# A four-layer attention and MLP kernel: engine loops written out, and a new order in the first batch's preparation

## The chip, the cores and the metric

One core of one Trainium2 chip runs the whole program. The metric is device microseconds of one execution. A core has TensorE (PE: matmuls; PEld: its weight loads), VectorE (DVE), ScalarE (ACT), GpSimd (POOL) and SyncE (SP), which only issues DMA transfers here. Each engine runs its own instruction stream in order, and the streams meet at semaphores.

## What is computed

Four layers in a row, each with a residual and a layer norm, on x of 8 batches x 1024 positions x 128 features, float32. The change lies mostly in the first layer, an attention of 16 heads of 8 features, computed over key blocks of 64 with a running maximum:

```python
def body(carry, kv):
    out, m, l = carry
    K_blk, V_blk = kv
    scores = jnp.einsum('bhqd,bhkd->bhqk', Q, K_blk) * SCALE
    M_ij = scores.max(axis=-1, keepdims=True)
    m_new = jnp.maximum(m, M_ij)
    corr = jnp.exp(m - m_new)
    exp_scores = jnp.exp(scores - m_new)
    chunk_sum = exp_scores.sum(axis=-1, keepdims=True)
    l_new = chunk_sum * corr + chunk_sum
    out_new = out * corr + jnp.einsum('bhqk,bhkd->bhqd', exp_scores, V_blk)
    return ((out_new, m_new, l_new), None)
...
x = _layernorm(x + _L0_attn_ref(x, ...), axis=-1)
x = _layernorm(x + _L0_ffn_ref(x, ...), axis=-1)     # gated MLP, 128 -> 512 -> 512 -> 512 -> 128
x = _layernorm(x + _L1_attn_ref(x, ...), axis=-1)    # causal attention, one head
x = _layernorm(x + _L1_ffn_ref(x, ...), axis=-1)     # soft mixture of 16 experts
```

Because `l_new` multiplies the whole sum by `corr`, only the last block's correction is left in the end: the kernel needs the row maximum over all blocks, and the maximum without the last block.

## The kernel before, in words

Four stages follow each other: `head_attention`, `gated_mlp`, `causal_attention`, `soft_experts`. In each, every engine has one function. Its work for the first batch (or pair) and for the last is written out; what lies between is a hardware loop, `eng.Fori`, in `each_batch` or `each_pair`. Inside such a loop semaphore values and addresses that depend on the batch come out of registers. In `head_attention` the loop runs over batches 1 to 6, in `gated_mlp` over pairs 1 to 6, in the other two stages over pairs 1 and 2.

**Units.** In `head_attention` the 16 heads form four groups of four (G = 4), and the 1024 queries two halves of 512. A batch is 8 units, u = 2 x group + half. A unit has 8 tiles of 128 keys. In each tile TensorE computes, for four heads, the scores of 128 keys against 512 queries (`score_tile`, line 472), ScalarE takes their exponentials (line 401), and one tile later TensorE multiplies them with the values (`values`, line 485) into the bank `acc`. Scores use three PSUM banks in turn (`ring`, in the order `TURNS`).

**The maxima, a unit ahead.** The row maxima are computed by a second pass of score matmuls, 16 pairs per unit (`max_pair`, line 462), two in each tile, half a unit and more ahead. VectorE reduces each pair (lines 305, 308) and forms the unit's `first_max` and `row_max` (lines 316, 318). GpSimd's `split_max` (lines 275 to 279) writes high part, low part and the difference into `max_parts`, TensorE turns that by four transposes (`turn_max`, line 494) at the end of tile 5, ScalarE copies it to `maxT` (`copy_max`, line 381), and SyncE's `place_max` sends two rows for each of the four heads into the rows 32 and 33 of `q_stack` (four transfers, line 163) and the difference to `d_scr` (line 168). So the next unit's scores come out with the maximum subtracted. The next unit's first score waits for `max_placed`.

**Stacks.** q and k are projected (`project`, lines 445 and 448; pieces of the next batch lie in tiles 1, 3, 6 of units 1, 2 and 5), split into a high and a low part (`split_piece` on GpSimd; on VectorE for batch 0), stored to `q_scr` and `k_scr` by SyncE (`store_q`, `store_k`, lines 138, 145) and loaded back group by group as `q_stack` and `k_stack` (`load_stacks`, lines 154, 156), 34 rows per head.

**The prologue.** Batch 0 is projected, split and stored whole, groups 0 and 1 are loaded, 16 pairs of maxima of unit 0 and 8 of unit 1 run, and then `turn_max(0)`. SyncE's order there is: three weights, x, constants, the stores, the loads of groups 0 and 1, `place_max`, then all later layers' weights.

Of the kernel before, what the change touches and what calls it, by code (L numbers as in the profile page):

```python
# [7 lines left out]
ALU = mybir.AluOpType  # L8
# [43 lines left out]
def head_attention(nc, t, ident, X, scr, loads):  # L52
# [4 lines left out]
    with ExitStack() as ctx:  # L57
# [34 lines left out]
        TURNS = []  # L92
        for tile in range(NT):
            TURNS += [("s", tile * G + h) for h in range(G)]
            TURNS += {1: [("p", 0)], 3: [("p", 1)], 5: [("n", 0)], 6: [("p", 2)]}.get(tile, [])
        assert len(TURNS) % len(ring) == 0
        PIECE_TILES = (1, 3, 6)

# [7 lines left out]
        projected, piece_copied = sem("projected"), sem("piece_copied")  # L106
        part_hi, part_lo = sem("part_hi"), sem("part_lo")
        q_stored, k_stored, z_stored = sem("q_stored"), sem("k_stored"), sem("z_stored")
        stack_loaded = [sem(f"stack_loaded{g}") for g in range(NG)]
        const_set, ones_loaded, pads_set, v_padded = sem("const_set_a"), sem("ones_loaded"), sem("pads_set"), sem("v_padded")  # L110
        max_scored, max_taken, first_done, max_done = sem("max_scored"), sem("max_taken"), sem("first_done"), sem("max_done")
# [8 lines left out]
        def each_batch(eng, body):  # L120

            body(0, True, False)
            with eng.Fori(1, B - 1) as b:
                body(b, False, False)
            body(B - 1, False, True)

# [4 lines left out]
        def _(sp):  # L131
# [10 lines left out]
            def store_k(n):  # L142
                sp.wait_ge(part_lo, n * 2 + 2)
                for r in range(2):
                    sp.dma_start(k_scr[n].rearrange("p (a r) s -> p r a s", r=2)[:, r, :, :],
                                 stage[1][:, :, :]).then_inc(k_stored, 16)

            def load_stacks(n, g):
                sp.wait_ge(q_stored, n * 16 + 16)
                sp.wait_ge(k_stored, n * 32 + 32)  # L150
                for tiles, src in ((q_st, q_scr), (k_st, k_scr)):
                    four = src[n, g * G * HD:(g + 1) * G * HD, :, :].rearrange("(p e d) j s -> e (d j) p s", p=2, e=2)
                    for e in range(2):
                        sp.dma_start(tiles[g][64 * e:64 * e + 32, :, :].bitcast(F32), four[e]).then_inc(stack_loaded[g], 16)
                for e in range(2):
                    sp.dma_start(q_st[g][64 * e + 32:64 * e + ROWS, :, :].bitcast(F32), z_scr[0]).then_inc(stack_loaded[g], 16)

            def place_max(b, unit, u):

                g, part = u % UNITS // 2, u % 2  # L160
                sp.wait_ge(max_copied, unit + 1)
                for h in range(G):
                    sp.dma_start(q_st[g][64 * (h % 2) + 32:64 * (h % 2) + ROWS, h // 2, part * CH:(part + 1) * CH].bitcast(F32),
                                 maxT[u % 2][32 * h:32 * h + 2, :]).then_inc(max_placed, 16)
                    if h == 0 and u == UNITS:
                        for kept in diff_kept:
                            sp.wait_ge(kept, b * (UNITS * 8) + UNITS * 8)
                sp.dma_start(d_scr[b + u // UNITS, g * G:(g + 1) * G, part * CH:(part + 1) * CH],
                             maxT[u % 2][2:P:32, :]).then_inc(diff_kept[u % 2], 16)

            def keep_output(n, unit, v):

# [13 lines left out]
            def store_denominators(n):  # L186
                sp.wait_ge(den_done, n + 1)
                sp.dma_start(r_scr.rearrange("b h (a c) -> (b h a) c", c=P)[bass.ds(n * P, P), :], sums[:, :]).then_inc(den_stored, 16)

            for tile, src in zip(w, (t["wqT"], t["wkT"], t["wvT"])):  # L190
                sp.dma_start(tile[:, :], src).then_inc(w_loaded, 16)
            load_x(0)
            sp.wait_ge(const_set, 2)
            for i, tile in enumerate((zeros[0:16, :, :, :].rearrange("p a b c -> p (a b c)"), minus[0:16, :])):
                sp.dma_start(z_scr[i].rearrange("r a (c s) -> (r a c) s", c=4), tile).then_inc(z_stored, 16)
# [1 line left out]
            for g in range(NG):  # L197
                for e in range(2):
                    sp.dma_start(k_st[g][64 * e + 32:64 * e + ROWS, :, :].bitcast(F32), z_scr[1]).then_inc(ones_loaded, 16)
            store_q(0)  # L200
            store_k(0)
            load_stacks(0, 0)
            load_stacks(0, 1)
            place_max(0, 0, 0)
            for dst, src, done in loads:
                sp.dma_start(dst, src).then_inc(done, 16)
# [32 lines left out]
        @block.gpsimd  # L239
        def _(pool):  # L240
            pool.memset(zeros[:, :, :, :], 0.0).then_inc(const_set, 1)
            pool.memset(minus[:, :], -1.0).then_inc(const_set, 1)
            pool.memset(max_parts[:, :, :], 0.0).then_inc(const_set, 1)
            pool.memset(v_pad[0][:, :, :, :], 0.0).then_inc(const_set, 1)
            pool.memset(v_pad[1][:, :, :, :], 0.0).then_inc(const_set, 1)
            pool.wait_ge(const_set, 5)
            for i in range(2):
                pool.memset(v_pad[i][P - KBLK:P, NT - 1, :, HD:HD + 1], 1.0).then_inc(pads_set, 1)
            pool.wait_ge(pads_set, 2)

            def split_piece(n, o):

                pool.wait_ge(piece_copied, n * PIECES + (2 * o + 2))
                wait(pool, (q_stored, k_stored)[o], n * (16, 32)[o])
                pool.tensor_tensor(stage[o][:, 0, :].bitcast(F32R), raw[:, o, :], zeros[:, 0, 0, 0:1].to_broadcast([P, S]),
                                   ALU.add).then_inc(part_hi, 1)
                pool.wait_ge(part_hi, n * 2 + (o + 1))
                pool.tensor_tensor(stage[o][:, 1, :].bitcast(F32R), raw[:, o, :], stage[o][:, 0, :],
                                   ALU.subtract).then_inc(part_lo, 1)

            def pad_values(n, g, group):

                pool.wait_ge(piece_copied, n * PIECES + PIECES)
                wait(pool, pv_done, (group - 1) * (2 * NT))
                pool.tensor_tensor(v_pad[g % 2][:, :, :, 0:HD],
                                   v_in[:, :, g * G * HD:(g + 1) * G * HD].rearrange("p t (h d) -> p t h d", d=HD),
                                   zeros[:, :, :, :], ALU.add).then_inc(v_padded, 1)

            def split_max(unit, u):

                parts = max_parts[:, :, :].rearrange("p q (h c) -> p h q c", h=G)
                flat = zeros[:, 0, :, 0:QT]
                wait(pool, max_turned, unit)
                pool.wait_ge(max_done, unit + 1)
                pool.tensor_tensor(parts[:, :, :, 0].bitcast(F32R), row_max[:, u % 2, :, :], flat, ALU.add).then_inc(max_hi, 1)  # L275
                pool.tensor_tensor(parts[:, :, :, 2], first_max[:, u % 2, :, :], row_max[:, u % 2, :, :],
                                   ALU.subtract).then_inc(max_split, 1)
                pool.wait_ge(max_hi, unit + 1)
                pool.tensor_tensor(parts[:, :, :, 1], row_max[:, u % 2, :, :], parts[:, :, :, 0], ALU.subtract).then_inc(max_split, 1)

            pad_values(0, 0, 0)
            split_max(0, 0)

            def batch(b, first, last):
                for u in range(UNITS):
                    unit = b * UNITS + u
                    if u % 2 == 0 and not (last and u == UNITS - 2):
                        g = u // 2 + 1
                        pad_values(b + g // NG, g % NG, b * NG + g)
                    if not (last and u == UNITS - 1):  # L290
                        split_max(unit + 1, u + 1)
# [72 lines left out]
        def _(act):  # L364
# [28 lines left out]
            def batch(b, first, last):  # L393
                for u in range(UNITS):
                    unit = b * UNITS + u
                    for tile in range(NT):
                        tiles = b * (UNITS * NT) + (u * NT + tile)
                        wait(act, pv_done, tiles - 1)
                        for h in range(G):
                            act.wait_ge(scored, b * (UNITS * NT * G) + ((u * NT + tile) * G + h + 1))  # L400
                            act.activation(prob[:, tile % 2, h, :], ring[bank_of(("s", tile * G + h))][:, :], ACT.Exp,  # L401
                                           scale=SCALE0).then_inc(exp_done, 1)
                        if tile == 5 and not (last and u == UNITS - 1):
                            copy_max(unit + 1, u + 1)
                        if tile == 7 and u == 1 and not first:
                            correct(b - 1)
# [9 lines left out]
        def _(pe):  # L416
# [86 lines left out]
            pe.wait_ge(ones_loaded, 8 * 16)  # L503
            for s in range(TILES):
                max_pair(0, 0, 0, s)
            for s in range(LEAD):
                max_pair(0, 1, 1, s)
            pe.wait_ge(const_set, 5)
            turn_max(0)

            def batch(b, first, last):
                for u in range(UNITS):
                    unit = b * UNITS + u
                    pe.wait_ge(max_placed, (unit + 1) * (G * 16))
                    for tile in range(NT):
                        for h in range(G):
                            score_tile(b, u, tile, h, last)
# [5 lines left out]
                            if h < 2:  # L523
                                i = 2 * tile + h
                                ahead, s = 1 + (i + LEAD) // TILES, (i + LEAD) % TILES
                                if not (last and u + ahead >= UNITS):
                                    max_pair(b + (u + ahead) // UNITS, unit + ahead, u + ahead, s)
                        if tile == 5 and not (last and u == UNITS - 1):
                            wait_bank(("n", 0), b, u, last)
                            turn_max(unit + 1)  # L530
                        if tile in PIECE_TILES and not last:
# [38 lines left out]
def gated_mlp(nc, ident, t, W, o_scr, r_scr, X):  # L570
# [4 lines left out]
    with ExitStack() as ctx:  # L575
# [34 lines left out]
        def each_pair(eng, body):  # L610

            body(0, True, False)
            with eng.Fori(1, B - 1) as b:
                body(b, False, False)
            body(B - 1, False, True)

# [239 lines left out]
def causal_attention(nc, ident, W, X):  # L856
# [5 lines left out]
    with ExitStack() as ctx:  # L862
# [36 lines left out]

        def each_pair(eng, body):  # L900
            body(0, True, False)
            with eng.Fori(1, B // 2 - 1) as b:
                body(b, False, False)
            body(B // 2 - 1, False, True)

# [206 lines left out]
def soft_experts(nc, ident, W, X, out):  # L1112
# [5 lines left out]
    with ExitStack() as ctx:  # L1118
# [70 lines left out]

        def each_pair(eng, body):  # L1190
            body(0, True, False)
            with eng.Fori(1, B // 2 - 1) as b:
                body(b, False, False)
            body(B // 2 - 1, False, True)

# [531 lines left out]
```

## Time and profile before

| | |
|---|---|
| median of 3 runs | 2854.7 us (2835.78 to 2955.92) |
| the profiled execution | 2858.65 us, of which its span is 2856.9 |
| PE busy | 2609.8 us, 91% of the span |
| DVE busy | 1836.8 us, 64% |
| ACT busy | 1557.4 us, 55% |
| POOL busy | 296.7 us, 10% |
| mean granted TensorE clock | 0.907 of full speed |

Busy times are of one profiled execution. Matmuls are pipelined and their ends are modelled, so a busy TensorE isn't TensorE at its peak, and the granted clock has to be read beside it: 0.50 is 1.2 GHz and 1.00 is 2.4 GHz. An idle time is followed by what released the engine; "issue" stands where the profile shows nothing that it waited for.

### The profile page before, as it was taken

Reading aid. Unit: us, or ns where it says so; the run is one execution under the profiler, and the core shown is the slowest. Engines: PE = TensorE matmul, PEld = TensorE weight load, DVE = VectorE, ACT = ScalarE, POOL = GpSimd, SP = SyncE. Lnnn points to the kernel's source line nnn. Section 1 sums busy time; section 2 is a strip of 40 time slices with the busy share of each in tenths; the row PEclk is TensorE's granted clock in tenths of the full one; section 3 lists DMA queues with packets and bytes.
Section 4 is the critical chain, followed back from the end, with each engine's and each line's share of the span. In section 5 each row is a group of like instructions: output and inputs, shape, how many; then the busy total and the mean of one; then the engine's idle time right before and its main releaser. Section 6 shows DMA issues by size and latency. Waiting matters only on the chain. (4 is left out here: it accounts for less than half of the span.)

```text
span 2856.9 us, 51130 instructions
## 1 busy us (share of the span) xinstructions
PE 2609.8 (91%) x17032; PEld 1241.3 (43%) x17032; DVE 1836.8 (64%) x3016; ACT 1557.4 (55%) x2929; POOL 296.7 (10%) x449
## 2 busy tenths in 40 slices
PE   4999999999999999999999979999999989885776
PEld 2333333333333333333333325545555447663665
DVE  4588886886885886885889812223322227766676
ACT  1577776775775775775777842222222224443453
POOL 0000100100100100100100000111100000003332
PEclk6599997996995996995999979999999989997998
DMA  3221211211301301311210010000000000000001
GB/s 122 78 80 43 82 36 29 81 35 30 96 21 29 95 21 29 96 24 34 87 37 24 5 50 23 22 22 22 11 22 11 0 1 1 1 1 1 16 15 30
DMA packets 54344, 104.44 MB, mean 37 GB/s; under 512 B 8256, under 2 KB 29920, under 8 KB 51936
## 3 DMA queue, kind: packets, MB, share of 16 engines
q1 hardware_dynamic: 54128, 101.52, 12.1%
q8 instruction: 140, 2.29, 0.3%
q14 instruction: 76, 0.62, 0.1%
HBM read 56.90 MB, written 43.55 MB: 35 GB/s over the span
## 5 line engine op out<-in xcount | busy, mean ns | idle before, releaser
L401 ACT ACTIVATE prob<-bank 128x512 f32<-128x512 f32 x2048 | 1096.9, 595 | 402.0 <-PE bank L472 391.4
L305 DVE TENSOR_REDUCE blk_max<-max_ps 128x2 f32<-128x1024 f32 x512 | 627.0, 1225 | 270.6 <-PE max_ps L462 262.3
L485 PE MATMUL bank<-prob,v_pad 128*32 128x256 f32 x8192 | 719.2, 426 | 34.6 <-DVE oT L325 34.4
L462 PE MATMUL max_ps<-k_stack,q_stack 34*128 34x512 f32 x2048 | 676.6, 517 | 29.1 <-DMA q_stack<-z_scr 18.6
L472 PE MATMUL bank<-q_stack,k_stack 34*128 34x512 f32 x2048 | 666.3, 462 | 31.5 <-issue 11.8
L308 DVE TENSOR_REDUCE blk_max<-max_ps 128x16 f32<-128x1024 f32 x512 | 623.9, 1219 | 46.2 <-PE max_ps L462 41.8
L472 PEld LDWEIGHTS bank<-q_stack,k_stack 34*128 34x128 f32 x2048 | 300.7, 203 | 303.4 <-ACT prob L401 163.6
L462 PEld LDWEIGHTS max_ps<-k_stack,q_stack 34*128 34x128 f32 x2048 | 256.6, 202 | 276.2 <-issue 250.0
L485 PEld LDWEIGHTS bank<-prob,v_pad 128*32 128x32 f32 x8192 | 167.7, 112 | 421.9 <-issue 227.2
L705 DVE SCALAR_TENSOR_TENSOR gated<-ring,w_s,silu 128x512 f32<-128x512 f32 x64 | 46.9, 749 | 354.2 <-ACT silu L762 266.5
L752 ACT ACTIVATE hid<-ring,w_g 128x512 f32<-128x512 f32 x128 | 88.0, 687 | 302.6 <-PE ring L819 302.4
L819 PE MATMUL ring<-hid,w_h 128*128 128x512 f32 x512 | 224.8, 592 | 0.0
L819 PE MATMUL ring<-gated,w_h 128*128 128x512 f32 x512 | 224.8, 592 | 0.0
L819 PEld LDWEIGHTS ring<-gated,w_h 128*128 128x128 f32 x512 | 96.1, 190 | 115.3 <-issue 111.7
L819 PEld LDWEIGHTS ring<-hid,w_h 128*128 128x128 f32 x512 | 96.1, 190 | 115.3 <-issue 115.3
L275 POOL TENSOR_TENSOR max_parts<-row_max,zeros 128x16 fp32r<-128x16 f32 x64 | 14.6, 228 | 1116.6 <-DVE row_max L318 1116.6
L803 PE MATMUL ring<-x1T,w_w 128*128 128x512 f32 x256 | 118.1, 606 | 0.7 <-ACT x1T L748 0.7
L950 ACT ACTIVATE pT<-turned 128x512 f32<-128x512 f32 (+2 forms) x96 | 43.6, 489 | 123.9 <-PE turned L1073 123.9
L1083 PE MATMUL outp<-xov,pT 128*128 128x128 f32 x576 | 77.7, 280 | 16.4 <-DVE pre_d L995 9.0
L762 ACT ACTIVATE silu<-ring,w_s 128x512 f32<-128x512 f32 x64 | 42.4, 686 | 89.0 <-PE ring L803 87.4
L1083 PEld LDWEIGHTS outp<-xov,pT 128*128 128x128 f32 x576 | 71.2, 193 | 31.3 <-issue 20.1
L1063 PE MATMUL score<-xT,yT 128*128 128x512 f32 (+2 forms) x192 | 74.5, 499 | 0.0
(177 smaller groups left out, 2152.0 us busy)
## 6 DMA issues: line engine op xcount, KB each, us to landing
q_scr<-X SPq DMA_DIRECT2D x8, 2048.0 KB, 6.9
k_scr<-X SPq DMA_DIRECT2D x16, 1024.0 KB, 9.2
q_stack<-q_scr SPq DMA_DIRECT2D x64, 256.0 KB
k_stack<-k_scr SPq DMA_DIRECT2D x64, 256.0 KB
X<-in_xT SPq DMA_DIRECT2D x8, 512.0 KB, 5.3
q_stack<-maxT SPq DMA_DIRECT2D x256, 4.0 KB
o_scr<-oT SPq DMA_DIRECT2D x256, 16.0 KB
inv<-r_scr SPq DMA_DIRECT2D x16, 256.0 KB, 3.2
```

The source lines that it names most:

```text
L305: dve.tensor_reduce(blk_max[:, u % 2, heads, q, 0], max_ps[half][:, :].rearrange("p (e k) -> p e k", e=2), AX_X, ALU.max).then_inc(max_tak ...
L308: dve.tensor_reduce(blk_max[:, u % 2, heads, q, 1:NBLK], max_ps[half][:, :].rearrange("p (e n k) -> p e n k", e=2, k=KBLK), AX_X, ALU.max) ...
L401: act.activation(prob[:, tile % 2, h, :], ring[bank_of(("s", tile * G + h))][:, :], ACT.Exp, scale=SCALE0).then_inc(exp_done, 1)
L462: mm = pe.matmul(max_ps[half][:, e * CH:(e + 1) * CH], q_st[g][rows, pair, q0:q0 + P], k_st[g][rows, pair, half * CH:(half + 1) * CH], sta ...
L472: pe.matmul(ring[bank_of(turn)][:, :], k_st[g][rows, h // 2, tile * P:(tile + 1) * P], q_st[g][rows, h // 2, part * CH:(part + 1) * CH], s ...
L485: mm = pe.matmul(acc[32 * h:32 * h + 32, cols], v_pad[g % 2][:, tile, h, :], prob[:, tile % 2, h, cols], start=(tile == 0 and half == 0), ...
L705: dve.scalar_tensor_tensor(gated[:, m, :], ring[(2 * m + 1) % 4][:, :], scales["s2"][:, m:m + 1], silu[:, m % 2, :], ALU.mult, ALU.mult).t ...
L752: act.activation(dst[:, m, :], ring[n % 4][:, :], ACT.Gelu, scale=scale[:, m:m + 1]).then_inc(gelu_done, 1)
L803: pe.matmul(ring[(2 * m + o) % 4][:, :], w[:, m * P:(m + 1) * P], x1T[:, :], start=True, stop=True).then_inc(ab_done, 1)
L819: mm = pe.matmul(ring[n % 4][:, :], w[:, k, m * P:(m + 1) * P], src[:, k, :], start=(k == 0), stop=(k == MC - 1))
L1063: mm = pe.matmul(score[i % 2][:, k * CH:k * CH + w], yT[par][:, i * P:(i + 1) * P], xT[par][:, k * CH:k * CH + w], start=True, stop=True)
L1083: mm = pe.matmul(outp[:, 0:D], pT[i % 2][:, j, :], xov[par][:, j, :], start=(j == 0), stop=(j == i))
```

## The change

- In all four stages the `Fori` loop becomes a Python loop: every batch or pair is written out in the instruction streams.
- Batch 0's split q and k are stored group by group (`store_first`), each group with a semaphore of its own, and group g's loads wait for that group alone. x is loaded ahead of the three weights.
- `max_parts` gets another layout, so that `place_max` sends two transfers of four rows instead of four of two rows.
- The maxima are turned at the end of tile 4 instead of tile 5; ScalarE's copy moves with it.
- In the prologue `turn_max(0)` stands behind two pairs of unit 1 instead of eight, and behind each of the other six pairs two multiplications of constants (`w[0]` with `minus`, 128x128 by 256 columns, float32) go into `acc`, which the first values overwrite.

```diff
-            TURNS += {1: [("p", 0)], 3: [("p", 1)], 5: [("n", 0)], 6: [("p", 2)]}.get(tile, [])
+            TURNS += {1: [("p", 0)], 3: [("p", 1)], 4: [("n", 0)], 6: [("p", 2)]}.get(tile, [])
...
             body(0, True, False)
-            with eng.Fori(1, B - 1) as b:
+            for b in range(1, B - 1):
                 body(b, False, False)
...
+            def store_first(o, g):
+                sp.wait_ge(part_lo, o + 1)
+                rows = slice(g * G * HD, (g + 1) * G * HD)
+                for r in range(2):
+                    dst = (q_scr[0, rows, 2 * r:2 * r + 2, :], k_scr[0, rows, :, :].rearrange("p (a r) s -> p r a s", r=2)[:, r, :, :])[o]
+                    sp.dma_start(dst, stage[o][rows, :, :]).then_inc(first_stored[g], 16)
+
             def load_stacks(n, g):
-                sp.wait_ge(q_stored, n * 16 + 16)
-                sp.wait_ge(k_stored, n * 32 + 32)
+                if n == 0:
+                    sp.wait_ge(first_stored[g], 4 * 16)
+                else:
+                    sp.wait_ge(q_stored, n * 16)
+                    sp.wait_ge(k_stored, n * 32)
...
-                for h in range(G):
-                    sp.dma_start(q_st[g][64 * (h % 2) + 32:64 * (h % 2) + ROWS, h // 2, part * CH:(part + 1) * CH].bitcast(F32),
-                                 maxT[u % 2][32 * h:32 * h + 2, :]).then_inc(max_placed, 16)
-                    if h == 0 and u == UNITS:
-                        for kept in diff_kept:
-                            sp.wait_ge(kept, b * (UNITS * 8) + UNITS * 8)
+                if u == UNITS:
+                    for kept in diff_kept:
+                        sp.wait_ge(kept, b * (UNITS * 8) + UNITS * 8)
+                for e in range(2):
+                    sp.dma_start(q_st[g][64 * e + 32:64 * e + ROWS, :, part * CH:(part + 1) * CH].bitcast(F32),
+                                 maxT[u % 2][32 * e:32 * e + 4, :]).then_inc(max_placed, 16)
...
+            load_x(0)
             for tile, src in zip(w, (t["wqT"], t["wkT"], t["wvT"])):
                 sp.dma_start(tile[:, :], src).then_inc(w_loaded, 16)
-            load_x(0)
...
-            store_q(0)
-            store_k(0)
+            for o in range(2):
+                store_first(o, 0)
             load_stacks(0, 0)
+            for o in range(2):
+                store_first(o, 1)
             load_stacks(0, 1)
+            for g in (2, 3):
+                for o in range(2):
+                    store_first(o, g)
             place_max(0, 0, 0)
...
-                parts = max_parts[:, :, :].rearrange("p q (h c) -> p h q c", h=G)
-                flat = zeros[:, 0, :, 0:QT]
+                parts = max_parts[:, :, :].rearrange("p q (e r) -> p e q r", r=32)
+                tops = row_max[:, u % 2, :, :].rearrange("p (a e) q -> p e q a", e=2)
+                flat = zeros[:, 0, :, :].rearrange("p e (q a) -> p e q a", a=2)[:, 0:2, :, :]
...
-                        if tile == 5 and not (last and u == UNITS - 1):
+                        if tile == 4 and not (last and u == UNITS - 1):
                             copy_max(unit + 1, u + 1)
...
             for s in range(TILES):
                 max_pair(0, 0, 0, s)
-            for s in range(LEAD):
+            for s in range(2):
                 max_pair(0, 1, 1, s)
             pe.wait_ge(const_set, 5)
             turn_max(0)
+            for s in range(2, LEAD):
+                max_pair(0, 1, 1, s)
+                for half in range(2):
+                    pe.matmul(acc[:, half * (CH // 2):(half + 1) * (CH // 2)], w[0][:, :], minus[:, :], start=True, stop=True)
...
-                    pe.wait_ge(max_placed, (unit + 1) * (G * 16))
+                    pe.wait_ge(max_placed, (unit + 1) * 32)
...
-                        if tile == 5 and not (last and u == UNITS - 1):
+                        if tile == 4 and not (last and u == UNITS - 1):
                             wait_bank(("n", 0), b, u, last)
                             turn_max(unit + 1)
```

The same replacement of `Fori` stands in the `each_pair` of the other three stages.

## Rows read from the trace of the kernel before

**Rows 1.** The page's part 2: granted TensorE clock, 40 slices of the span, tenths.
```profile
PEclk6599997996995996995999979999999989997998
```

**Rows 2.** Timeline of SyncE, line 168: start us, us, engine, line, operation, tiles, count.
```profile
182.22 0.55 SPq L168 DMA_DIRECT2D d_scr<-maxT  x1
...
272.69 0.55 SPq L168 DMA_DIRECT2D d_scr<-maxT  x1
...
365.43 0.61 SPq L168 DMA_DIRECT2D d_scr<-maxT  x1
...
456.50 0.62 SPq L168 DMA_DIRECT2D d_scr<-maxT  x1
...
1490.32 0.62 SPq L168 DMA_DIRECT2D d_scr<-maxT  x1
```

**Rows 3.** Timeline of TensorE where batch 1 ends and batch 2 begins.
```profile
460.44 0.49 PE L472 MATMUL bank<-q_stack,k_stack 34*128 34x512 f32 x1 [2.21 <-issue]
```

**Rows 4.** Windows; columns as in the answer's head: stretch, length, then busy times.
```profile
core 0: us, PE busy (x) PEld busy (x) DVE busy (x) ACT busy (x) POOL busy (x), PEclk, DMA share, GB/s
...
470.00:480.00 10.00, 10.00 (x60) 3.08 (x58) 6.34 (x7) 5.38 (x10) 0.60 (x3) 0.50 0.01 2
```

**Rows 5.** Timeline of TensorE in batch 2, unit 1: the first projection.
```profile
504.78 2.08 PE L445 MATMUL bank<-X,w_q 128*128 128x512 f32 x2
```

**Rows 6.** Windows of TensorE: stretch, length, busy, granted clock, DMA share, GB/s.
```profile
508.00:510.00 2.00, 2.00 (x22) 0.85 0.00 0
```

**Rows 7.** Timeline: the first scores of batch 0 and of batch 1.
```profile
65.39 0.79 PE L472 MATMUL bank<-q_stack,k_stack 34*128 34x512 f32 x1 [4.45 <-DMA q_stack<-maxT]
...
274.72 0.50 PE L472 MATMUL bank<-q_stack,k_stack 34*128 34x512 f32 x1
```

**Rows 8.** Timeline of TensorE in `gated_mlp`: down projections of chunks 2, 3, 4.
```profile
1814.41 3.73 PE L828 MATMUL down_c<-w_w,hid 128*128 128x128 f32 x32
...
1853.64 3.73 PE L828 MATMUL down_c<-w_w,hid 128*128 128x128 f32 x32
...
1892.88 3.73 PE L828 MATMUL down_c<-w_w,hid 128*128 128x128 f32 x32
```

**Rows 9.** Timeline of TensorE in `soft_experts`: slot matmuls of batches 0, 1, 5.
```profile
2630.34 3.62 PE L1562 MATMUL slot_hid<-disp,xn 128*128 128x256 f32 x16
...
2659.22 3.62 PE L1562 MATMUL slot_hid<-disp,xn 128*128 128x256 f32 x16
...
2780.64 3.62 PE L1562 MATMUL slot_hid<-disp,xn 128*128 128x256 f32 x16
```

**Rows 10.** Timeline of all engines in the prologue.
```profile
15.12 1.99 SPq L145 DMA_DIRECT2D k_scr<-X  x2
25.36 0.81 SPq L154 DMA_DIRECT2D q_stack<-q_scr  x2
...
32.68 1.22 PE L462 MATMUL max_ps<-k_stack,q_stack 34*128 34x512 f32 x4 [18.58 <-DMA q_stack<-z_scr]
...
50.64 0.80 PE L462 MATMUL max_ps<-k_stack,q_stack 34*128 34x512 f32 x2 [0.34 <-DVE blk_max L305]
...
52.69 0.23 POOL L279 TENSOR_TENSOR max_parts<-row_max,max_parts 128x16 f32<-128x16 f32 x1
...
59.83 1.11 PE L494 MATMUL bank<-ident,max_parts 128*128 128x128 f32 x4
```

**Rows 11.** Timeline of all engines in batch 1, unit 7, tiles 4 and 5.
```profile
448.51 0.50 PE L462 MATMUL max_ps<-k_stack,q_stack 34*128 34x512 f32 x2
448.55 0.24 POOL L279 TENSOR_TENSOR max_parts<-row_max,max_parts 128x16 f32<-128x16 f32 x1
...
449.74 0.50 PE L472 MATMUL bank<-q_stack,k_stack 34*128 34x512 f32 x1
```

**Rows 12.** Windows of the prologue: batch 0's stores, then its stack loads.
```profile
22.00:24.00 2.00, 0.00 (x0) 0.00 (x0) 0.00 (x0) 0.00 (x0) 0.00 (x0) 0.50 1.03 410
...
30.00:32.00 2.00, 0.00 (x0) 0.00 (x0) 0.00 (x0) 0.00 (x0) 0.00 (x0) 0.50 1.04 227
```

More of the change, by code:

```diff
@@ L108, in head_attention @@
         q_stored, k_stored, z_stored = sem("q_stored"), sem("k_stored"), sem("z_stored")
+        first_stored = [sem(f"first_stored{g}") for g in range(NG)]
         stack_loaded = [sem(f"stack_loaded{g}") for g in range(NG)]
@@ L161, in place_max @@
                 sp.wait_ge(max_copied, unit + 1)
-                for h in range(G):
-                    sp.dma_start(q_st[g][64 * (h % 2) + 32:64 * (h % 2) + ROWS, h // 2, part * CH:(part + 1) * CH].bitcast(F32),
-                                 maxT[u % 2][32 * h:32 * h + 2, :]).then_inc(max_placed, 16)
-                    if h == 0 and u == UNITS:
-                        for kept in diff_kept:
-                            sp.wait_ge(kept, b * (UNITS * 8) + UNITS * 8)
+                if u == UNITS:
[4 more added lines that the diff above has]
+                                 maxT[u % 2][32 * e:32 * e + 4, :]).then_inc(max_placed, 16)
                 sp.dma_start(d_scr[b + u // UNITS, g * G:(g + 1) * G, part * CH:(part + 1) * CH],
-                             maxT[u % 2][2:P:32, :]).then_inc(diff_kept[u % 2], 16)
+                             maxT[u % 2][64:64 + G, :]).then_inc(diff_kept[u % 2], 16)
             def keep_output(n, unit, v):
@@ L253, in split_piece @@
                 pool.wait_ge(piece_copied, n * PIECES + (2 * o + 2))
-                wait(pool, (q_stored, k_stored)[o], n * (16, 32)[o])
+                for g in range(NG if n == 1 else 0):
+                    pool.wait_ge(first_stored[g], 4 * 16)
+                wait(pool, (q_stored, k_stored)[o], (n - 1) * (16, 32)[o])
                 pool.tensor_tensor(stage[o][:, 0, :].bitcast(F32R), raw[:, o, :], zeros[:, 0, 0, 0:1].to_broadcast([P, S]),
@@ L269, in split_max @@
             def split_max(unit, u):
-                parts = max_parts[:, :, :].rearrange("p q (h c) -> p h q c", h=G)
-                flat = zeros[:, 0, :, 0:QT]
+                parts = max_parts[:, :, :].rearrange("p q (e r) -> p e q r", r=32)
+                tops = row_max[:, u % 2, :, :].rearrange("p (a e) q -> p e q a", e=2)
+                flat = zeros[:, 0, :, :].rearrange("p e (q a) -> p e q a", a=2)[:, 0:2, :, :]
                 wait(pool, max_turned, unit)
                 pool.wait_ge(max_done, unit + 1)
-                pool.tensor_tensor(parts[:, :, :, 0].bitcast(F32R), row_max[:, u % 2, :, :], flat, ALU.add).then_inc(max_hi, 1)
-                pool.tensor_tensor(parts[:, :, :, 2], first_max[:, u % 2, :, :], row_max[:, u % 2, :, :],
-                                   ALU.subtract).then_inc(max_split, 1)
+                pool.tensor_tensor(parts[:, 0:2, :, 0:2].bitcast(F32R), tops, flat, ALU.add).then_inc(max_hi, 1)
+                pool.tensor_tensor(max_parts[:, :, 64:64 + G].rearrange("p q h -> p h q"), first_max[:, u % 2, :, :],
+                                   row_max[:, u % 2, :, :], ALU.subtract).then_inc(max_split, 1)
                 pool.wait_ge(max_hi, unit + 1)
-                pool.tensor_tensor(parts[:, :, :, 1], row_max[:, u % 2, :, :], parts[:, :, :, 0], ALU.subtract).then_inc(max_split, 1)
+                pool.tensor_tensor(parts[:, 0:2, :, 2:4], tops, parts[:, 0:2, :, 0:2], ALU.subtract).then_inc(max_split, 1)
             pad_values(0, 0, 0)
@@ L612, in each_pair @@
             body(0, True, False)
-            with eng.Fori(1, B - 1) as b:
+            for b in range(1, B - 1):
                 body(b, False, False)
@@ L901, in each_pair @@
             body(0, True, False)
-            with eng.Fori(1, B // 2 - 1) as b:
+            for b in range(1, B // 2 - 1):
                 body(b, False, False)
@@ L1191, in each_pair @@
             body(0, True, False)
-            with eng.Fori(1, B // 2 - 1) as b:
+            for b in range(1, B // 2 - 1):
                 body(b, False, False)
```

## The prediction

> **What bounds the kernel now.** I read the page's slices first. TensorE is busy nearly throughout, so I went to the clock beside it: [rows 1] shows it low at the start, then again in slices 7, 10, 13, 16 and 19, evenly spaced, and no more between there and the end of the attention. Next, SyncE's timeline, where line 168 leaves one row per unit and eight per batch [rows 2]. From 272.69 to 456.50 one batch takes 183.81 us. From 456.50 to 1490.32 five batches take 1033.82, or 206.8 each. The extra comes in spells: TensorE's timeline at the end of batch 1 [rows 3] shows 2.21 us of idle put down to "issue" (nothing that the profile shows released it), exactly where the loop over batches returns. Behind it the window [rows 4] has TensorE busy for 10.00 of 10 us at a granted clock of 0.50, which is 1.2 of 2.4 GHz. The stage is bound by TensorE, so the half clock goes straight into time. What brings the clock back is to be seen in [rows 5, 6]: from 460.44 on, scores, maxima and values kept TensorE busy at 0.50, as in [rows 4]; 44 us later, at 504.78, the first projection of the next batch ran (2.08 us, full 128x128 weights), and within 508 to 510 the mean was 0.85.
>
> **Attention loop written out: 114.8 us.** The loop runs over batches 1 to 6, so it returns five times. Five batches behind a return cost 1033.82 - 5 x 183.81 = 114.8 more than the one that is entered without one [rows 2], or 23.0 per return: the gap and the spell behind it. Batch 1 is entered from the written-out batch 0, in the same order of work, and its first score stands in its place with no idle time beside it [rows 7]. So I take all of it; what's late next at a boundary is nothing.
>
> **Register work: 7 us.** In the loop semaphore values and addresses come out of registers. Four units of batch 0 (written out, full clock) take 272.69 - 182.22 = 90.47, the same four of batch 1 take 456.50 - 365.43 = 91.07 [rows 2]: 0.15 per unit, and 48 units stood in the loop. Bounds 0 and 7.
>
> **The other loops: 4 us.** In the gated MLP the down projections come 39.23 apart inside a pair (1814.41 to 1853.64) and 39.24 across a return (1853.64 to 1892.88) [rows 8]: the return hides behind the matmuls still in TensorE's queue. Five returns, no gain. The Trainium skill's "Runtime: NRT & Kernel Launch", section "Instruction fetch mechanics", says that a taken branch whose target isn't held forces a fetch and a stall. The 2.21 us agree, the 39.24 us don't. The causal attention has one return and many waits on ScalarE; I take 0, bound 2.2. In the experts stage the slot matmuls come 28.88 apart in written-out code (2630.34 to 2659.22), and the four intervals that touch the loop take 2780.64 - 2659.22 = 121.42 [rows 9], 5.9 more than 4 x 28.88. Part of that may be the clock; I take 4, bounds 0 and 6.
>
> **Constants multiplied in the prologue: 26 us.** Before, the first score of batch 0 starts at 65.39 and line 168 of its unit 3 at 182.22: 116.8 us. In batch 1 the same stretch is 274.72 to 365.43: 90.7 [rows 2, 7]. The difference, 26.1, is the first batch at half clock until its projections. The twelve added multiplications have full 128x128 weights and f32 columns, like the projection that stands ahead of the rise in [rows 5, 6], and come back to back with six pairs of maxima. I expect the clock up two or three pairs in, and kept: in [rows 2] the mixed stream holds it for a whole batch.
>
> Their price: a projection of 512 columns took 2.08 at half clock [rows 5], so two of 256 columns about that, and half of it at full. A pair of maxima takes 0.80 at half [rows 10] and 0.50 at full [rows 11]. Two pairs at half and four at full: 2 x 2.88 + 4 x 1.54 = 11.9; all six at half 17.3; all at full 9.2. The turn now comes behind two pairs instead of eight: VectorE and GpSimd have the parts ready at 52.92, and the turn takes 1.11 [rows 10], so it would end near 54.1 (before: 60.94). 54.1 + 11.9 = 66.0 against the old 65.39: a cost of about 0.7 (bounds: a gain of 2, a cost of 6). The placing is covered by that: from the end of the turn to the first score it took 65.39 - 60.94 = 4.45 with four transfers, and it has two now. Without the dummies it would be a bare wait of some 3 us in this place.
>
> **First batch's stacks by groups: 6.5 us.** Before, both k stores are issued by 17.11, but the loads go out only at 25.36, when all 4.2 MB have landed, and the first pair starts at 32.68 [rows 10]. Group 0 now waits for its own 1.05 MB. 128-partition stores moved 410 GB/s, stack loads of 32 partitions 227 [rows 12]. The new stores have 32 partitions, so I take the nearer row, 227: q's half runs while k is still being split; k's half then ends near 19; with the 0.6 us or so that a release takes, the loads go out near 19.7, 5.7 earlier (at 410 GB/s: 7). The Trainium skill's "SBUF — State Buffer", "Door 1: The DMA port swizzle", speaks against this edit: partitions 0 to 31 reach 8 of 16 ports. The trace agrees with about half, as far as loads can stand for stores (227 against 410); by the full rate the term would be 1.3 larger. The load itself took 7.3 us beside group 1's; now it runs beside group 1's stores, so I leave it, with 0 to 2 to gain. X's issue ahead of three weights is worth 0 to 1.4, and I take 0.8. More issues (16 stores for 3, each under 1 us on SyncE) lie ahead of group 1's loads and the first placing, but the placing isn't due before 54. Sum 6.5, bounds 3 and 10.
>
> **Turn at tile 4 and two transfers: 0.** The split of a unit's maxima ends at 448.79, tile 4 ends where tile 5's first score starts, 449.74 [rows 11]: the turn fits with 0.95 us to spare (somewhat less in a few units). It was never waited for at full clock: the placing's four transfers landed before the unit's end. Moving it frees nothing, and if the cover is gone it costs TensorE a wait in front of all scores of tile 5, with ScalarE's exponentials behind them. GpSimd does as many operations, SyncE two issues fewer; neither is on the path. Bounds 0 and 31 (0.5 x 63).
>
> **Sum.** 114.8 + 7 + 4 + 26 - 0.7 + 6.5 = 157.6. The profiled execution took 2858.65 (span 2856.9), 0.1% from the median 2854.7: 2858.65 - 157.6 = 2701.
>
> **Rivals.**
> - The dummies don't lift the clock, or it falls in tile 0 of unit 0, where there are no values yet to fill TensorE. For: the clock is at 0.50 through the old prologue, and mixed work never lifted it. Against: [rows 5, 6]. The 26 are lost and the dummies run at half (another 5.4): 2732. Chance 0.15.
> - The turn at tile 4 comes slightly too early and waits 0.5 each time: 2701 + 31 = 2732. Against: the 0.95 us. Chance 0.05.
> - Slower: the turn waits for GpSimd as long as a return does, 2.2 us, in the two units of a batch behind its long splits of q and k. Such a gap brings the clock down and costs 23.0. Fourteen of them: 322, so 2701 + 322 = 3023. It decides from seven (157.6 / 23.0). For: the margin is thin and splits share GpSimd's queue. Against: they stand behind the unit's own split in that queue and end a unit earlier. Chance 0.03.
> - It doesn't do what it says: the gap at a batch's end is not the return's, and stays. 2701 + 114.8 = 2816. Against: batch 1's entry. Chance 0.04.
> - By the page's rule on branches, the other stages' seven returns stall too, hidden in these rows: 7 x 2.2 = 15.4 more, 2686. Against: 39.24. Chance 0.03.
>
> The forecast has 0.70. The range takes in the forecast with the bounds of its terms, the rule's case and the two at 2732: 2683 to 2740. A change within 2% can't be told from none in this kernel: 2801 to 2916 counts as the same. Faster 0.93, same 0.04, slower 0.03.
>
> **What would show it.** The clock at 1.00 from the first unit to the end of the attention, no "issue" gap of 2 us on TensorE's score line, line 168's rows 22.3 to 24 apart in every unit; the first pair of maxima near 26; the first score near 59 to 60; down projections still 39.24 apart. Clock spells at any batch's start, or a first unit longer than 24 us, would make it wrong.

## The result, and the profile after

The changed kernel took 2751.03 us at the median of four executions (2696.6 to 2779.37), the kernel before 2859.1. The ratio is 0.9508 with a 95% interval from 0.9344 to 0.9671; it compares the executions that no long spell of half clock disturbed, 2696.6 and 2725.22 on the changed kernel's side. Their mean is 2711, and the forecast was 2701. Of six more executions on another chip (e5 below) five took 2692.1 to 2699.4 and one 2727.4. Of the ten, six lie at 2692 to 2699, two at 2725 to 2727, two at 2777 to 2779. So there are two things to explain: where some 160 us went, and what puts up to 80 of them back.

The profiled execution is one of the long ones: 2776.85 us, span 2775.1. Its clock by slices, against [rows 1]:

```profile
PEclk6555999999999999999999979999999989997998
```

The spells in slices 7, 10, 13, 16 and 19 are gone. The one at the start is longer than before: it fills slices 2 to 4. SyncE's timeline (the row of line 168 is now line 179) puts it into numbers:

```profile
49.85 0.41 SPq L179 DMA_DIRECT2D d_scr<-maxT  x1
...
315.65 0.41 SPq L179 DMA_DIRECT2D d_scr<-maxT  x1
...
1410.55 0.41 SPq L179 DMA_DIRECT2D d_scr<-maxT  x1
```

The first row is the prologue's, the second stands at the end of batch 0, the third at the end of batch 6. Batches 1 to 6 take 1094.9 us, 182.5 each; before they took 1490.32 - 272.69 = 1217.6 [rows 2]. That is 122.7 less. The rows of line 179 stand a tile earlier in a unit than those of line 168 did, since the turn moved, so batch 0 is measured between first scores. It took 209.3 us (65.39 to 274.72 [rows 7]) and takes 260.1: its own first score stands at 61.34 (below), batch 1's at 321.42.

```profile
321.42 0.49 PE L491 MATMUL bank<-q_stack,k_stack 34*128 34x512 f32 x1
```

In e5's profiled execution (2699.44 us) of the same kernel it takes 181.1:

```profile
60.31 0.50 PE L491 MATMUL bank<-q_stack,k_stack 34*128 34x512 f32 x1
...
241.37 0.49 PE L491 MATMUL bank<-q_stack,k_stack 34*128 34x512 f32 x1
```

These 79.0 us are the whole difference between the two executions (77.4), give or take 2.

Where batch 1 ends TensorE's timeline has no gap any more; the next unit's first score follows the last values at once, where [rows 3] had 2.21 us:

```profile
503.31 0.64 PE L504 MATMUL bank<-prob,v_pad 128*32 128x256 f32 x8
503.88 0.50 PE L491 MATMUL bank<-q_stack,k_stack 34*128 34x512 f32 x1
```

The prologue, in the timeline of all engines:

```profile
18.89 0.80 SPq L165 DMA_DIRECT2D q_stack<-q_scr  x2
...
26.25 1.22 PE L481 MATMUL max_ps<-k_stack,q_stack 34*128 34x512 f32 x4 [12.57 <-DMA q_stack<-z_scr]
...
46.62 1.09 PE L513 MATMUL bank<-ident,max_parts 128*128 128x128 f32 x4 [0.50 <-POOL max_parts L298]
...
48.36 2.07 PE L532 MATMUL bank<-minus,w_q 128*128 128x256 f32 x4
...
58.79 1.13 PE L532 MATMUL bank<-minus,w_q 128*128 128x256 f32 x4
...
61.34 0.50 PE L491 MATMUL bank<-q_stack,k_stack 34*128 34x512 f32 x1
```

The loads go out at 18.89 instead of 25.36, the first pair starts at 26.25 instead of 32.68 [rows 10], and the two multiplications behind a pair fall from 2.07 to 1.13 us: the clock is up. The first score starts at 61.34. Then, in windows of one microsecond of TensorE (length, busy, granted clock, DMA share, GB/s):

```profile
63.00:64.00 1.00, 1.00 (x5) 1.00 0.31 75
64.00:65.00 1.00, 1.00 (x11) 0.97 0.82 252
65.00:66.00 1.00, 1.00 (x8) 0.50 1.03 361
```

The clock falls 3.6 us into unit 0, just behind its first tile. It comes back at about 266:

```profile
264.00:266.00 2.00, 2.00 (x10) 0.50 0.00 0
266.00:268.00 2.00, 2.00 (x20) 0.92 0.00 0
```

Between the two, TensorE was busy without a break. Five pieces of projection, at 102, 113, 129, 153 and 253 us, passed without lifting the clock; the sixth, at 263.59, stands ahead of the rise.

### The profile page after: what moved, and what is told of

It is laid out like the page before. It is cut to its first block and busy times, and to the rows that moved or that the text cites. A ratio compares the mean times of both kernels' runs of the same rounds, so it can differ in the third digit from the quotient of the medians.

```text
span 2775.1 us, 43682 instructions
## 1 busy us (share of the span) xinstructions
PE 2554.2 (92%) x17056; PEld 1228.3 (44%) x17056; DVE 1832.4 (66%) x3016; ACT 1563.4 (56%) x2929; POOL 296.3 (11%) x449
## 3 DMA queue, kind: packets, MB, share of 16 engines
q8 instruction: 135, 2.21, 0.3%
## 5 line engine op out<-in xcount | busy, mean ns | idle before, releaser
L504 PE MATMUL bank<-prob,v_pad 128*32 128x256 f32 x8192 | 694.2, 413 | 33.2 <-DVE oT L344 32.4
L481 PE MATMUL max_ps<-k_stack,q_stack 34*128 34x512 f32 x2048 | 659.3, 500 | 20.5 <-DMA q_stack<-z_scr 12.6
L491 PE MATMUL bank<-q_stack,k_stack 34*128 34x512 f32 x2048 | 647.5, 449 | 15.8
L491 PEld LDWEIGHTS bank<-q_stack,k_stack 34*128 34x128 f32 x2048 | 291.3, 196 | 277.2 <-ACT prob L420 157.3
```

Source lines behind the costliest of these rows:

```text
L481: mm = pe.matmul(max_ps[half][:, e * CH:(e + 1) * CH], q_st[g][rows, pair, q0:q0 + P], k_st[g][rows, pair, half * CH:(half + 1) * CH], sta ...
L491: pe.matmul(ring[bank_of(turn)][:, :], k_st[g][rows, h // 2, tile * P:(tile + 1) * P], q_st[g][rows, h // 2, part * CH:(part + 1) * CH], s ...
L504: mm = pe.matmul(acc[32 * h:32 * h + 32, cols], v_pad[g % 2][:, tile, h, :], prob[:, tile % 2, h, cols], start=(tile == 0 and half == 0), ...
```

## The experiments

Each was timed beside the kernel before on the same chip. Times are medians, with the lowest and the highest execution.

**e1: the loops alone.** The kernel before, all four stages written out.

```diff
-            with eng.Fori(1, B - 1) as b:
+            for b in range(1, B - 1):
```

> The kernel before with nothing changed but the loops of all four stages written out. My theory: the five returns in the attention cost 114.8 us, register work 7, the experts' loop 4, so about 2733 us with batch 0 as in the trace of before (clock low until about 137 us); no spell of half clock behind batch 1's start. Batch 0's own spell stays, and if it lasts until unit 5, as in the changed kernel's trace, up to 50 us more. Rival (the gain of the changed kernel comes mostly from the new prologue and the earlier turn): above 2800.

2720.5 us (2713.9 to 2732.1), ratio 0.9587 (0.9537 to 0.9636). The theory holds; the rival is out. The clock of its profiled execution has one spell, at the start:

```profile
PEclk6699999999999999999999899999999989997998
```

Batch 1 takes 182.42 us by the same SyncE rows, the five behind it 182.43 each. So the returns are worth the 114.8 of the forecast, and the register work 183.81 - 182.4 = 1.4 per batch, 8 in all.

```profile
64.61 0.53 SPq L168 DMA_DIRECT2D d_scr<-maxT  x1
...
261.23 0.52 SPq L168 DMA_DIRECT2D d_scr<-maxT  x1
...
443.65 0.52 SPq L168 DMA_DIRECT2D d_scr<-maxT  x1
...
1355.79 0.52 SPq L168 DMA_DIRECT2D d_scr<-maxT  x1
```

Batch 0 took 196.6 by these rows, 12 less than in the trace of before (208.4, from the row below to 272.69 [rows 2]) without any edit to it: its spell ended earlier.

```profile
64.29 0.56 SPq L168 DMA_DIRECT2D d_scr<-maxT  x1
```

**e2: no constants.** The changed kernel without the twelve multiplications.

```diff
-                for half in range(2):
-                    pe.matmul(acc[:, half * (CH // 2):(half + 1) * (CH // 2)], w[0][:, :], minus[:, :], start=True, stop=True)
```

> The changed kernel without the twelve multiplications of constants; nothing that reaches the output is left out. Theory: the first score comes some 10 us earlier (near 51 instead of 61 us), the clock is at 0.50 when it starts and stays there until projections lift it, every time; 2720 to 2775 us, never the 2697 of the changed kernel's best run. Rival (the multiplications lift the clock for nothing, since it falls again in tile 0): the time spreads as the changed kernel's does and is 10 us shorter at the median.

2713.9 us (2707.7 to 2722.6). Neither was quite right. The first score starts at 54.15, not 51: the six pairs at VectorE's pace stand in front of it. In its profiled execution the clock is at 0.50 there, but the projections of unit 1 lifted it, so the spell is short. The first, at 97.28, passed at 0.50; the rise stands behind the second (a row of the timeline, then windows of TensorE):

```profile
107.94 2.08 PE L464 MATMUL bank<-X,w_q 128*128 128x512 f32 x2
```

```profile
108.00:110.00 2.00, 2.00 (x6) 0.50 0.02 4
110.00:112.00 2.00, 2.00 (x17) 0.83 0.00 0
```

Without the constants the kernel is 15 to 22 us behind the good executions of the changed kernel, and ahead of its bad ones.

**e3: tile 0 filled.** The changed kernel, with constants where unit 0 has no values yet.

```diff
                                 elif not (first and u == 0):
                                     values(b, unit - 1, u - 1, NT - 1, h // 2)
+                                else:
+                                    for half in range(2):
+                                        pe.matmul(acc[:, half * (CH // 2):(half + 1) * (CH // 2)], w[0][:, :], minus[:, :], start=True, stop=True)
```

> The changed kernel, and in tile 0 of the first unit, where there are no values yet to multiply, four more multiplications of constants (two behind the second score, two behind the fourth). Theory: the clock falls in the changed kernel because tile 0 of unit 0 leaves TensorE too little to do; filled, it stays at 1.00 into batch 1 in nearly every run, 2695 to 2705 us with hardly any spread. Rival (it falls for another reason, such as the end of the run of constants itself): the same spread as the changed kernel, 2697 to 2780, plus about 1 us.

2696.4 us (2692.6 to 2698.8), ratio 0.9494 (0.9448 to 0.954). Windows of TensorE, as above; the first score stands at 60.25:

```profile
60.00:65.00 5.00, 5.00 (x32) 1.00 0.88 254
65.00:70.00 5.00, 4.88 (x50) 1.00 0.94 274
70.00:75.00 5.00, 4.88 (x48) 1.00 0.68 157
```

The clock stays, in this trace and by the times in all six executions; with the runs below it is thirty of thirty. What the changed kernel lacked was work in tile 0. How that work holds the clock isn't shown: the profile has TensorE busy all the time in that tile without it, too, and in e5's profiled execution the same unfilled tile (from 60.31) was passed at 1.00.

**e4 and e10: whose return it is.** The kernel before with TensorE's attention loop alone written out (e4), and with ScalarE's too (e10).

```diff
-            each_batch(pe, batch)
+            each_batch(pe, batch, True)
```

> The kernel before with TensorE's loop in the attention alone written out; the other engines keep theirs. Theory: the 2.21 us is TensorE's own return, so the gap and the spells behind it go and about 110 of the 114.8 us are gained: 2745 us. Rival: ScalarE's and VectorE's returns take as long and hold TensorE up through the score banks, the gap stays above 1.5 us, the clock falls as before, and the time is above 2820.

2840.4 us (2809.2 to 2902.5), ratio 0.9962 (0.9908 to 1.0017): no gain, and my theory is out. At the end of batch 1, in the timeline of all engines:

```profile
448.50 3.26 ACT L405 ACTIVATE prob<-bank 128x512 f32<-128x512 f32 x6 [2.27 <-PE bank L476]
...
449.15 0.50 PE L476 MATMUL bank<-q_stack,k_stack 34*128 34x512 f32 x1 [1.57 <-ACT prob L405]
```

TensorE returns no more, but it waits 1.57 us for a score bank that ScalarE hasn't emptied, and the clock falls all the same (0.56 in the window from 450 to 460). ScalarE's 2.27 us is put down to the bank, but the batch's first score, which ScalarE takes first, had been written by 446.1:

```profile
445.61 0.50 PE L476 MATMUL bank<-q_stack,k_stack 34*128 34x512 f32 x1
```

So it is ScalarE's own return, as e10 shows. Over the five returns the waits of TensorE are (first the kernel before, where TensorE returns itself, then e4; us in total, times, longest):

```profile
PE bank L472 <- issue: 11.8, 5, 2.6
...
PE bank L476 <- ACT prob L405: 6.6, 5, 1.6
```

The five batches behind e4's waits take 104 us more than five times its batch 1; in the kernel before it was 114.8.

> The kernel before with TensorE's and ScalarE's loops in the attention written out, the others' kept. With TensorE's alone the gap was still there, waiting for ScalarE (1.57 us on TensorE, 2.27 on ScalarE). Theory: ScalarE's return was the second of equal waits; VectorE's is next, and TensorE waits for the maxima's banks about 1 us; the clock falls less often, 2740 to 2820 us. Rival one: ScalarE's was the last that mattered, 2725 to 2745. Rival two: VectorE's costs as much, 2820 and more.

2724.0 us (2718.8 to 2724.8): rival one. VectorE's loop is left, but its return doesn't show on TensorE. The one wait where batch 1 ends is the first row; e1, without any loop, has it as well (second row), there and at the start of nearly every unit:

```profile
449.82 0.64 PE L489 MATMUL bank<-prob,v_pad 128*32 128x256 f32 x8 [0.57 <-DVE oT L329]
...
449.49 0.64 PE L485 MATMUL bank<-prob,v_pad 128*32 128x256 f32 x8 [0.58 <-DVE oT L325]
```

Its batches take 182.5 us. So the clock fell behind waits of 2.17 to 2.57 us (before) and 0.97 to 1.58 us (e4) at this place, and not behind 0.57. Of the five engines, to write out two was enough. That TensorE had to be one of them is argued from its own 2.2 us: no run wrote out ScalarE's loop alone.

**e5: the changed kernel again.**

> The changed kernel as it is, beside the kernels with tile 0 filled. Theory (the clock falls in tile 0 of the first unit in some executions, and then waits for a projection that lifts it): times spread over 2697 to 2780 us, in step with the mean granted clock, 0.38 us for each us at 0.50. Rival (the wide spread was one chip's): all within 10 us of 2700.

2693.8 us (2692.1 to 2727.4); five of six within 8 us, and one that by its mean clock (0.956, the others 0.968 to 0.973) had a spell. Theory and rival are both half right: the same kernel has the spell in some executions and not in others. One in six here and three in four before are too few to tell whether chips differ.

**e6: stores as before.** e3 with batch 0 stored whole (`store_q(0)`, `store_k(0)`, and the loads waiting for `q_stored` and `k_stored`).

> The changed kernel with tile 0 filled (2696.4 us), but batch 0's q and k stored whole again, and the loads of all groups waiting for that. Theory: the first pair of maxima moves from 26.3 to about 32 us, and all behind it; 2702 us. Rival (the stores by groups gain nothing, because 32-partition transfers take twice as long): 2696.

2701.7 us (2697.4 to 2707.7). e7, which ran beside it, took 2696.9, and e3 2696.4: the stores by groups are worth about 5. The first pair starts at 31.86, 5.6 later than in the changed kernel:

```profile
31.86 1.22 PE L471 MATMUL max_ps<-k_stack,q_stack 34*128 34x512 f32 x4 [18.82 <-DMA q_stack<-z_scr]
```

**e7: turned at tile 5.** e3 with `tile == 5` in both places and in `TURNS`.

> The changed kernel with tile 0 filled (2696.4 us), the maxima turned at the end of tile 5 again, with the two transfers. Theory: neither place is waited for; 2696, within 2 us. Rival (the earlier turn gains by taking the placing's last transfer off the unit's end): 0.2 us in each of 63 units, 2709. Other rival (the turn at tile 4 costs TensorE a wait): 2685.

2696.9 us (2694.1 to 2698.3), where e3 took 2696.4 and, on a third chip, 2694.4. The three are within what chips differ by; neither rival's 11 to 13 us is there. What is left, 0 to 3 us, isn't resolved.

**e8: the later stages' loops back.** e3 with `Fori` in the three later stages.

> The changed kernel with tile 0 filled (2696.4 us), but the three later stages with their loops as before. Theory: the gated MLP and the causal attention take as long as written out, the experts 4 us more; 2700. Rival (a return costs 2.2 us in each stage): 7 x 2.2 = 15.4 more, 2712. Other rival (the later stages gain nothing at all): 2696.

2704.5 us (2699.9 to 2705.9), 7.6 more than e7 beside it. The gated MLP has no part in it: from its first down projection to its last, e8 takes 584.85 us and e3 584.85. From the end of the last one to the end of the span e8 takes 529.9 us and e3 524.7: 5.2 lie in the causal attention and the experts (the kernel before, with the same loops, has 532.3 there). In the causal attention the copies of x come 28.1 to 28.6 apart against 27.99. The rest lies in the stretch between attention and MLP, 95.7 us in e8, which differs by some us from trace to trace anyway (92.8 in e12, 97.7 in e5, from line 179's last row to the first down projection).

**e9 and e11: constants throughout the prologue.** e3 with 22 (e9) or 30 (e11) multiplications while TensorE waits for the first stacks, and one behind each pair instead of two behind six.

```diff
+            constants(22)
             pe.wait_ge(piece_copied, PIECES)
...
             for s in range(TILES):
                 max_pair(0, 0, 0, s)
+                constants(1)
```

> The changed kernel with tile 0 filled (2696.4 us), and the constants spread over the whole prologue: 22 while TensorE waits for the first stacks (some 10 us at full clock), one behind each pair of maxima in place of two behind six of them. Theory: the clock, high since the projections, doesn't fall in the prologue; the six last pairs go at VectorE's pace of 1.13 us instead of 2.7, and the first score comes 5 to 6 us earlier; 2691. Rival (the 22 run at half clock in some executions and delay the first pair by up to 6 us): 2696 to 2703.

The idea rests on a row that the prediction had passed over: behind batch 0's own projections the clock is up, in the kernel before as well, and it falls while TensorE waits for the stacks (0.50 at 22 [rows 12]). The row is a window of the kernel before, with columns as in [rows 4]:

```profile
14.00:16.00 2.00, 0.10 (x1) 0.00 (x0) 1.09 (x1) 0.60 (x1) 0.77 (x1) 1.00 0.79 328
```

e9 took 2720.7 us (2707.8 to 2789.0): worse than e3, by more than the rival said. The 22 ran at full clock, but ended early:

```profile
26.51 0.50 PE L481 MATMUL max_ps<-k_stack,q_stack 34*128 34x512 f32 x2 [3.18 <-DMA q_stack<-z_scr]
```

About 1 us behind the idle 3.18 us the clock was lost (windows of TensorE), and pairs with one multiplication each didn't bring it back, though TensorE was busy without a break:

```profile
27.00:29.00 2.00, 2.00 (x7) 0.62 0.21 70
29.00:31.00 2.00, 2.00 (x6) 0.50 0.69 201
```

It stayed at 0.50 until 119 us.

> The kernel with constants throughout the prologue, with 30 of them instead of 22 while TensorE waits for the first stacks, so that no idle time is left there (22 left 3.18 us, and the clock fell in it and wasn't lifted by one multiplication per pair in 45 us). Theory: without that gap the clock stays at 1.00, the pairs go at VectorE's 1.13 us and the first score comes near 55 us; 2691. Rival (one multiplication per pair doesn't hold the clock either, since VectorE's pace leaves TensorE idle between them): it falls among the first pairs, and the time is 2708 to 2790 again.

2690.2 us (2686.0 to 2693.5), ratio 0.9422 (0.9389 to 0.9455). Eight multiplications more, no gap, and the same pairs hold the clock that they couldn't lift:

```profile
27.54 0.50 PE L481 MATMUL max_ps<-k_stack,q_stack 34*128 34x512 f32 x2
...
54.72 0.50 PE L491 MATMUL bank<-q_stack,k_stack 34*128 34x512 f32 x1
```

```profile
25.00:30.00 5.00, 5.00 (x23) 1.00 0.66 228
...
45.00:50.00 5.00, 4.91 (x21) 1.00 0.00 0
```

The first score comes at 54.72 instead of 60.25, as the theory had it.

> The changed kernel with tile 0 filled, once more, beside the one above. Theory: 2692 to 2699 in every run. Rival (the six even runs were luck): a run of 2725 or more among them.

**e12: e3 again,** beside e11: 2694.4 us (2691.4 to 2701.7), by the times no execution with a spell. With e3, e6, e7 and e8, which carry the same fill, that makes 30 executions without one, the longest 2707.7, where the changed kernel had four in ten. e11 is 4.2 us faster than e12 at the median, though the highest of e11 (2693.5) lies above the lowest of e12 (2691.4). By the medians it is faster than the changed kernel and the one before.

## Why the prediction was right, and where it wasn't

**Attention loop and register work, 114.8 + 7: right.** Measured 122.7 in the trace of the changed kernel, 123.0 in e5's, and the parts by e1 are 114.8 and 8. The mechanism was incomplete: the forecast put the gap on TensorE's own return. e4 shows that with TensorE's return gone ScalarE's keeps nearly all of the loss (104 of 114.8). Both took about 2 us and lay side by side, so TensorE's row showed only its own.

**Other loops, 4: too small.** Behind the MLP they cost 5.2 by e8's trace and 7.3 by that of before (532.3 against 525.0 in e5); e8's 7.6 by time takes in the stretch ahead of the MLP. The gated MLP's 39.24 us per chunk stayed 39.24, written out, so nothing was hidden in those rows, and the last rival has no part there. The Trainium skill's "Runtime: NRT & Kernel Launch", "Instruction fetch mechanics", says that a taken branch to code that isn't held costs a fetch and a stall. The trace agrees with a stall in the attention (2.17 to 2.57 us at TensorE's returns), though no run here shows that it is a fetch; in the MLP's rows there is none. The term of the causal attention, taken as 0, is about 0.25 per batch, 1.9 from the second copy of x to the last (before 168.63, after 166.75); the rest is the experts'.

**Constants, 26: the step that failed is "and kept".** The lift came as told, in the fourth pair instead of behind two or three; the first score moved to 61.34 where the sum had 59.6. Then, in the profiled execution, the clock fell just behind tile 0; of the ten, three more had a spell by their times and mean clocks, but no trace shows where. That is the first rival, close to its place, and e3 bears out its reason ("where there are no values yet to fill TensorE"): four more multiplications there, and it's kept. One of the signs that I had named ("line 168's rows 22.3 to 24 apart in every unit") shows it: in the profiled execution the second and third row of line 179 stand 39.5 us apart (82.83 to 122.37). The rival's price was wrong. I charged 31, taking the spell of the trace of before as its length. It cost some 30 in two executions and about 80 in two others, because a projection doesn't always lift the clock: the first did in e1 (at 108.22), the second in e2, the third in the trace of before (at 134.60), the sixth in the changed kernel's. Why, stays open; no run here changes only that. This is what carried the first median of four, 2751, past the range, while the median of all ten, 2698.0, lies 3 us from the forecast.

The 26 itself was the price of one execution. With the prologue of before, batch 0 takes 208.4 us in the trace of before, but 196.5 to 196.9 in those of e1, e4 and e10; read from one of these the term would have been 14. By time, e2 without constants is 17.5 us behind e3, which ran beside it.

**In an execution where it was kept, the sum holds in its parts.** e5's 2699.44 is 159.2 below 2858.65. Up to the first score of batch 1 it gains 33.4 (274.72 against 241.37; the forecast's 26 - 0.7 + 6.5 make 31.8), in batches 1 to 6 123.0 (121.8), behind them 2.9 (4). The last is the 7.3 behind the MLP less what the stretch into it lost. That the first lies so near is in part luck: it is measured against the same execution that the 26 were read from, which had the longest first spell of four.

**Stacks by groups, 6.5: right.** The first pair came 6.43 earlier. By e6, where x's earlier issue stays in, 5.6 of it in the trace and about 5 by time are the groups'. The half rate for 32 partitions was the right row, if a little high: while group 0's stores ran, the windows of TensorE (the last two numbers are DMA share and GB/s) show 197 GB/s, where whole stores had 410 [rows 12].

```profile
13.00:15.00 2.00, 0.68 (x7) 1.00 0.94 197
15.00:17.00 2.00, 0.00 (x0) 1.00 0.91 197
```

The Trainium skill's "SBUF — State Buffer", "Door 1: The DMA port swizzle", says that partitions 0 to 31 reach 8 of the 16 ports. The trace agrees: 197 is 48% of the whole stores' rate.

**Turn at tile 4, 0: right.** In a unit of batch 1 the split ends at 404.11 and the turn starts at 405.00, with 0.89 us to spare (forecast 0.95); behind the prologue the least of the whole trace is 0.57:

```profile
403.87 0.24 POOL L298 TENSOR_TENSOR max_parts<-row_max,max_parts 128x16 f32<-128x16 f32 x1
...
405.00 0.66 PE L513 MATMUL bank<-ident,max_parts 128*128 128x128 f32 x4
```

The only wait of a turn for GpSimd in the whole trace is the prologue's 0.50. The slower rival never came near.

## What to carry to other kernels

A short gap on TensorE has two prices, the gap and the spell of half clock behind it; here some 2.2 us cost 23. Look at the clock behind each gap, and at the engines beside TensorE too: a second gap of the same length may hide behind the first, and one taken away alone gains nothing. Work that is put in to lift the clock has to reach, without a gap or a thin stretch, into work that holds it, and it's judged over many executions, not by one.

## What the runs showed of the hardware that I hadn't expected

- The same work holds a clock that it doesn't lift. Pairs of maxima with one 128x128 by 256 multiplication each ran at 1.00 from 27.5 to 54 us in e11. In e9, behind a gap of 3.18 us, they ran at 0.50 from about 28 us until the end of the prologue, busy all the time.
- TensorE's clock can stay down for 200 us of unbroken work: from 65 to 266 us in the changed kernel's profile, past five projections.
- Waits of 0.97 to 1.58 us at the returns in e4 brought the clock down each time; waits of 0.57 or 0.58 us at nearly every unit's start never did (57 of at most 0.6 us in the changed kernel's trace).
- A loop's return takes nearly as long on ScalarE (1.67 to 2.28 us in e4) as on TensorE (2.17 to 2.57 us in the kernel before).
